# Moving transposes, ternary weights and row moments into the second half of an attention stage

**Profiler page.** The page is one execution under the profiler, slowest core; times in us unless marked ns, Lnnn a source line. Parts: engine busy times, 40 slices in busy tenths (PEclk is TensorE's granted clock), DMA queues, the critical chain, the costliest instruction groups (busy, mean ns, idle before and its releaser), DMA issues.

```text
span 1852.9 us, 46157 instructions
## 1 busy us (share of the span) xinstructions
PE 1819.6 (98%) x20555; PEld 1337.8 (72%) x20564; DVE 1022.5 (55%) x2447; ACT 750.9 (41%) x1147; POOL 53.6 (3%) x45
## 2 busy tenths in 40 slices
PE   7999999999999999999999999999999999999998
PEld 6777777777777777777777777777777776565544
DVE  5454545454555555555555464646464544664886
ACT  4243434343434343434334343434342432435465
POOL 0000000000000000000000000000000002161000
PEclk9999999999999999999999999999999999999999
DMA  7020201010101010101011011101110104433000
GB/s 209 1 72 10 73 2 59 24 58 16 58 25 58 16 47 28 55 28 47 27 55 28 24 50 33 50 24 50 33 50 24 50 4 155 158 125 109 2 18 29
DMA packets 76660, 91.74 MB, mean 50 GB/s; under 512 B 36656, under 2 KB 53040, under 8 KB 74800
## 3 DMA queue, kind: packets, MB, share of 16 engines
q1 hardware_dynamic: 76464, 88.80, 15.4%
HBM read 83.52 MB, written 4.19 MB: 47 GB/s over the span
## 4 chain that ended last, share of the span: by engine, by line
PE 95%; DVE 2%; issue 1%; ACT 1%; DMA 0%; SPq 0%; DVEq 0%
PE PS L380 24%; PE PS L381 21%; PE PS L382 20%; PE PS L457 6%; PE PS L932 6%; PE PS L439 6%; PE PS L480 6%; PE PS L963 3%; PE PS L1006 1%; PE PS L1025 0%; PE PS L1056 0%; DMA c_raw<-in_ctx 0%; PE PS L1037 0%; DVE prob L671 0%; PE PS L998 0%
## 5 line engine op out<-in xcount | busy, mean ns | idle before, releaser
L380 PE MATMUL PS<-c_hi,wk_hi 128*128 128x512 f32 (+2 forms) x1024 | 375.3, 367 | 9.7 <-DVE c_lo L1678 9.7
L381 PE MATMUL PS<-c_lo,wk_hi 128*128 128x512 f32 (+2 forms) x1024 | 355.3, 347 | 0.0
L382 PE MATMUL PS<-c_hi,wk_lo 128*128 128x512 f32 (+2 forms) x1024 | 352.2, 344 | 0.2 <-issue 0.2
L542 ACT ACTIVATE kT<-PS,bk_col 128x512 f32<-128x512 f32 (+2 forms) x176 | 111.2, 633 | 532.3 <-PE PS L382 532.3
L380 PE MATMUL PS<-wv_hi,c_hi 128*128 128x512 f32 x768 | 314.2, 409 | 0.6 <-DVE kT L544 0.6
L671 DVE CUSTOM_DVE_ANT_0 prob<-PS,nmask,nmax 128x402 f32<-128x402 f32 x384 | 221.2, 632 | 155.8 <-issue 155.8
L381 PE MATMUL PS<-wv_lo,c_hi 128*128 128x512 f32 x768 | 305.3, 398 | 0.0
L382 PE MATMUL PS<-wv_hi,c_lo 128*128 128x512 f32 x768 | 301.1, 392 | 0.0
L380 PEld LDWEIGHTS PS<-c_hi,wk_hi 128*128 128x128 f32 x1024 | 192.9, 188 | 114.3 <-issue 54.0
L600 ACT ACTIVATE prob<-prob,nmax 128x1608 f32<-128x1608 f32 x128 | 208.4, 1632 | 18.1 <-DVE nmax L671 18.1
L382 PEld LDWEIGHTS PS<-c_hi,wk_lo 128*128 128x128 f32 x1024 | 193.2, 189 | 23.0
(11 more groups left out here) (195 smaller groups left out, 1823.8 us busy)
## 6 DMA issues: line engine op xcount, KB each, us to landing
c_raw<-in_ctx SPq DMA_DIRECT2D x31, 1024.0 KB, 5.4
c_raw<-in_ctx SPq DMA_DIRECT2D x16, 644.0 KB, 4.7
c_raw<-in_ctx SPq DMA_DIRECT2D x18, 512.0 KB, 4.1
raw<-in_w_gate SPq DMA_DIRECT2D x2, 2048.0 KB, 10.2
raw<-in_w_up SPq DMA_DIRECT2D x2, 2048.0 KB, 7.9
raw<-in_w_down SPq DMA_DIRECT2D x2, 2048.0 KB, 8.3
pair_raw<-in_ctx SPq DMA_DIRECT2D x16, 128.0 KB, 3.1
x_n<-in_x SPq DMA_DIRECT2D x1, 2048.0 KB, 12.3
```

The lines of the kernel that those rows point to most:

```text
L380: pe.matmul(psum, lh, rh, start=(i == 0), stop=False)
L381: pe.matmul(psum, lh, rl, start=False, stop=False)
L382: last = pe.matmul(psum, ll, rh, start=False, stop=(i == n - 1))
L542: ins = eng.activation(dst, src, ACT.Identity, bias=bk_col[:, g:g + 1])
```

**Timings so far.**

| What | Before |
|---|---|
| Time, median of 3 runs | 1854.23 us (1853.67 to 1854.74) |
| Profiled execution | 1855.1 us, its span 1852.9 us |
| TensorE (PE) busy, whole span | 1819.6 us (98%) |
| VectorE (DVE) busy, whole span | 1022.5 us (55%) |
| ScalarE (ACT) busy, whole span | 750.9 us (41%) |
| 1697.00 to 1709.00, the turn between the halves | PE 10.37, DVE 5.65, ACT 5.00 us busy |
| 1709.00 to 1738.55, steps of the second half | PE 27.80, DVE 23.11, ACT 9.03 us busy |
| 1738.55 to 1755.20, up to the first gate product | PE 16.59, DVE 15.85, ACT 6.80 us busy |

**Computes.**

```python
# x: (16, 64, 512), 16 heads of 32; ctx: (16, 1601, 512)
x = x + xattn(layernorm(x), ctx)            # about nine tenths of the time
x = x + attn(layernorm(x))                  # self-attention, 64 rows per batch
x = x + ffn(layernorm(x))

def attn(h):                                # after q, k, v (with rotary factors) per head
    p = softmax(q @ k.T / sqrt(32))
    return (p @ v) @ wo.T + bo

def ffn(h):                                 # bitlinear(a, w) = act_quant(a) @ weight_quant(w).T
    gate = silu(bitlinear(h, w_gate))
    return bitlinear(gate * bitlinear(h, w_up), w_down)

def weight_quant(w):                        # ternary weights
    scale = 1 / clip(mean(abs(w)), 1e-5)
    return clip(round(w * scale), -1, 1) / scale

def act_quant(a):                           # per row, 8 bits
    scale = 127 / clip(max(abs(a), axis=-1), 1e-5)
    return clip(round(a * scale), -128, 127) / scale
```

**Patch.** In each half the output tiles are turned as soon as their own steps are divided: tile 0 ahead of the first half's last weighing, tiles 4, 5 and 6 ahead of the second half's, tile 7 after the product of tile 4. The scores of the first two steps of the second half come directly behind the first half's last weighing. The mean of the down weights and their four ternary quarters are made within the second half's steps, and the moments of rows 0 to 3 are taken one row at a time. `pT2` gets buffers of its own for each half; ScalarE's copy of tile 4 waits for the last weighing, because it writes over that half's values.

```diff
-        pT2 = [last_quarter.put(f"pT2_{i}", [P, 4, P]) for i in range(2)]
+        pT2 = [[last_quarter.put(f"pT2_{i}", [P, 4, P]) for i in range(2)],
+               [Area(bias_at + 2 * 4 * D).put("pT2_2", [P, 4, P]), late.put("pT2_3", [P, 4, P])]]
...
-        TAIL += [("o", p, "act") for p in GROUPS[1]] + [("z", p, "dve") for p in GROUPS[1]]
+        TAIL += [("o", p, "act") for p in GROUPS[1][0:3]] + [("z", 4, "dve"), ("o", RT - 1, "act")]
+        TAIL += [("z", p, "dve") for p in GROUPS[1][1:4]]
...
-                if i in (GROUPS[0][0], GROUPS[1][0]):
-                    pe.wait_ge(o2_taken, STEPS // 2 * (i // 4 + 1))
+                pe.wait_ge(o2_taken, STEPS // 2 * (i // 4) + 5 + i % 4)
...
-                self_scores(first // 2)
+                if u == 0:
+                    self_scores(first // 2)
...
             attend(0, [("v", p) for p in GROUPS[1]])
+            fill2(pe, "o", 0)
             self_weigh(STEPS // 2 - 1)
-            fill2(pe, "o", 0)
+            self_scores(STEPS // 4)
             fill2(pe, "o", 1)
             fill2(pe, "o", 2)
             fill2(pe, "o", 3)
             fill2(pe, "w", 2)
             attend(1, [("z", p) for p in GROUPS[0]])
+            for kind, i, _ in TAIL[ALONE:ALONE + 3]:
+                fill2(pe, kind, i)
             self_weigh(STEPS - 1)
-            for kind, i, _ in TAIL[ALONE:-4]:
+            for kind, i, _ in TAIL[ALONE + 3:-4]:
                 fill2(pe, kind, i)
...
-                if i == 0:
-                    act.wait_ge(pv2_done, STEPS // 2)
+                if i in (GROUPS[0][0], GROUPS[1][0]):
+                    act.wait_ge(pv2_done, STEPS // 2 * (i // 4 + 1))
...
-            for p in GROUPS[1]:
+            for p in GROUPS[1][0:3]:
                 act_empty(act, "o", p)
             layernorm_sqrt(act, GROUPS[0], r2, ln3_step, ln3_sqrt)
+            act_empty(act, "o", RT - 1)
...
+                    if u and st == first:
+                        total_weights(2)
+                        mean_weight(2)
                     if st - first >= 2:
                         take_output2(st - 2)
+                    if u and st - first in (1, 2, 4, 6):
+                        ternary(2, (1, 2, 4, 6).index(st - first))
                     if st - first in (3, 5, 7):
                         m = (st - first) // 2 - 1
                         dve_empty(dve, "z" if u else "v", m if u else 4 + m)
-                        if u:
-                            ternary(2, m)
+                        if u and m:
+                            layernorm_moments(dve, [m - 1], added_rows("z"), x_res, st2, ln3_step)
...
-            total_weights(2)
-            mean_weight(2)
             attend(1)
             take_output2(STEPS - 2)
             dve_empty(dve, "z", 3)
+            layernorm_moments(dve, [2], added_rows("z"), x_res, st2, ln3_step)
             take_output2(STEPS - 1)
-            ternary(2, 3)
...
-            layernorm_moments(dve, GROUPS[0], added_rows("z"), x_res, st2, ln3_step)
+            layernorm_moments(dve, [3], added_rows("z"), x_res, st2, ln3_step)
```

More of the change, by code:

```diff
@@ L1056, in self_weigh @@
                             mm = pe.matmul(PS[S * i:S * i + S, 4 + par, q * (DK + 1):(q + 1) * (DK + 1)],
-                                           pT2[st % 2][keys, q, S * i:S * i + S],
+                                           pT2[u][st % 2][keys, q, S * i:S * i + S],
                                            v2[keys, u, 2 * j + i, 4 * octet + q, :], start=True, stop=True)
@@ L1154, in attend @@
                             act.wait_ge(pv2_done, t - 1)
-                        act.activation(pT2[t % 2][:, :, :].rearrange("p q c -> p (q c)"), PS[:, 2 + t % 2, :],
+                        act.activation(pT2[u][t % 2][:, :, :].rearrange("p q c -> p (q c)"), PS[:, 2 + t % 2, :],
                                        ACT.Copy).then_inc(pT2_ready, 1)
```

**Predicted.** TensorE was taken to set the pace, with only its waits to shorten. Gains of 1.2 + 0.5 + 0.1 us (smaller waits) less 1.9 gave -0.1, so no change: 1854.0 us, 8 times in 10 between 1852.4 and 1855.6.

**After the run.** New time over old: 1.0019, so close to no change.

The changed kernel took 1857.9 us (median of 20 runs, 1854.26 to 1863.35), the kernel before beside it 1854.74 us (20 runs, 1852.11 to 1857.36): a ratio of 1.0019, interval 1.0013 to 1.0025. It is slower by 3.2 us, outside the range of the forecast. The execution profiled after took 1856.92 us, 1.0 us less than the median, so its trace explains one of the quicker runs.

What follows compares the result with a forecast made beforehand.

Steps and rivals of the forecast that it cites:

- The 1.2 us counted as won at the turn between the halves: At the turn, TensorE's waits of 0.92 and 0.29 us nearly vanish; the second half starts 1.2 us earlier.
- That a ternary quarter costs 1.22 + 0.69 us: On VectorE, one ternary pair costs 1.22 + 0.69 = 1.91 us; three now stand between maxima of pairs of steps.
- The last turning comes 1.9 us later than the new schedule would allow: In step 6 TensorE has no output products to run meanwhile, so the last turning comes 1.9 us later.
- The 0.5 us counted as won at the end: At the second half's end, waits of 0.45 and 0.78 us go, one of about 0.7 us comes: 0.5 us won.
- That TensorE has products to run beside the quarters of steps 2 and 4: In steps 2 and 4 of the second half, TensorE runs output products during the ternary pairs; no cost counted there.
- The strongest way to the other side: Ternary pairs in steps 2 and 4 also hold up the next scores, about 1.3 us each: 1857; no separate chance given.

**Why the prediction was wrong.**

The prediction was 1854.0 us, no change, between 1852.4 and 1855.6; the kernel took 1857.9 us, a ratio of 1.0019 (1.0013 to 1.0025) to the kernel before.

**The main cause** is where the four ternary quarters of the down weights were put on VectorE. With the quarters in their old places and everything else of the change kept, the kernel took 1851.4 us, 2.2 us less than the kernel before. With the quarters moved and nothing else of the change, it took 1856.9 us, 3.3 us more than the kernel before. The place in step 6 costs by itself, and so do those in steps 1, 2 and 4 together. The quarter in step 6 stands between the two maxima of the last pair of steps, where TensorE has no output product left to run: with all quarters in their old places but this one, the kernel took 1857.7 us, 4.4 us more than the kernel before. With only this one put back to its old place, and the others left in steps 1, 2 and 4, it took 1856.1 us, 2.5 us more than the kernel before (ratio 1.0008, 1.0000 to 1.0017) and 4.7 us more than with all four in their old places.

Two steps of the prediction failed. It took every quarter at 1.22 + 0.69 us and so put the one in step 1 at nothing; that one took 3.00 + 2.36 us beside GpSimd and undid the gain at the turn, by a wait of 1.12 us. And it had no term for the clock, which cost 1.5 us behind the wait in step 6. Step by step, with steps counted from 0 within the second half:

- **The 1.2 us counted as won at the turn between the halves were won.** The trace has 1.3 us: the first turning of the second half comes 9.15 us after the weighing that both traces share, before 10.43.
- **That a ternary quarter costs 1.22 + 0.69 us failed for the one that ran beside GpSimd.** The sum took the length from a trace in which GpSimd had finished scaling, and it gave the quarter in step 1, ahead of the maximum of step 2, no cost. That one now took 3.00 + 2.36 us while GpSimd's four passes took 9.23 in place of 7.81. Step 2's turning waited 1.12 us, and the 1.3 us were gone before step 4. At 1.91 us the quarter would have ended at 1710.5 (an estimate), ahead of step 2's scores at 1711.8: what cost was its length beside GpSimd. The Trainium skill, page "SBUF — State Buffer", section "Who interferes with whom", says that VectorE in its faster two-port modes and GpSimd lock a pair of ports against each other for a whole instruction, and that the later one waits. The trace fits: the first pass grew by 1.78 us, a little less than one GpSimd pass of 1.98, and in the three traces in which no quarter overlapped GpSimd all took 1.22 and 0.69 again. Which mode the passes ran in, no trace here names.
- **"The last turning comes 1.9 us later than the new schedule would allow" was right in size:** TensorE waited 1.82 us, the same in a second trace. But the balance set the 1.2 us of the turn against it, which had been lost in step 2.
- **The 0.5 us counted as won at the end were about right:** the waits of 0.24, 0.45 and 0.78 us went, one of 0.78 us for the copy of tile 4 came, 0.7 us won.
- **That TensorE has products to run beside the quarters of steps 2 and 4 was right** in the changed kernel: behind them the turnings of steps 3 and 5 came without a wait.
- **What the sum had no term for is the clock.** Behind the wait of 1.82 us TensorE's granted clock was 0.50, 1.2 GHz, for about 3.4 us, and the turning, weighing and product there took 1.5 us more than before. In the second trace of the same kernel the clock was 0.50 from 1732 to 1738. A lower clock was the rule: the mean clock was under 1.000 in 17 of 20 runs of the changed kernel, against 5 of 32 and 7 of 21 runs of the kernel before. The changed kernel's three runs at 1.000 took 1854.3 to 1855.6 us, while its median was 1857.9. The Trainium skill, page "TensorE: Matmul & The Clock Gate", Part 1, says that the array's clock is held at half unless recent activity releases it. The trace agrees: half and full are the two levels here, and the fall follows the idle stretch.
- **The strongest way to the other side**, that the quarters in steps 2 and 4 hold up the next scores too, at 1857, came near the time by luck: in the changed kernel neither held up anything. It is no idle thought, though: in the trace with only the last quarter put back, the quarter of step 2 fell beside GpSimd, took 1.26 + 2.27 us, and held up the next scores by 1.02 us.

In the first trace the terms add up: 1.3 won at the turn, 1.3 lost in step 2, 1.85 in step 6, 1.5 to the clock, 0.7 won at the end, 2.65 us in all; the stretch from a weighing that both traces share to the first gate product grew by 2.61, from 54.59 to 57.20.

The two costs don't add up: as long as a quarter stands in step 6, freeing the others from GpSimd won nothing. With one quarter in step 6 and none beside GpSimd the kernel took 1857.7 us (ratio 1.0021) and the changed kernel 1856.0 (1.0018) on the same chip. With all four behind GpSimd's work, in steps 3 to 6, each took its short time, and the kernel took 1860.2 us, with waits of 0.70 and 2.50 us ahead of turnings.

One part stays open. The traces explain the runs that were traced, and several of these were quick ones. With only the quarters moved, the one traced run had the wait of 1.83 us, kept the full clock and took 1853.2 us, while the median was 1856.9. With the quarter of step 6 alone put back the clock was still under 1.000 in 8 of 11 runs, and its trace showed half clock only near 1675, ahead of the changed steps. Where the slower runs lost the clock, and why more often than the kernel before, was not seen. That the clock makes up the rest of the medians is argued from their mean clocks, not shown. The traces also differ ahead of anything that was changed: the first scores of the self-attention start between 1670.8 and 1673.6 us, a spread nearly as large as the effect, so a single trace's time is no measure of its kernel.

**What to carry to other kernels.**

Work moved onto an engine "with time to spare" is paid where the engine that sets the pace has nothing else to run; look for the step whose filler is missing, here the last but one, and put nothing there. Take the length of a moved operation from a stretch in which the same neighbours run as in its new place. A wait of two microseconds on TensorE can cost more than itself: behind one of 1.82 us the lower clock took another 1.5. And read one trace as one run: where the median lies microseconds above it, the trace does not explain the median.

**What the runs showed of the hardware.**

- TensorE's granted clock fell to 0.50 behind a wait of 1.82 us in both traces of the changed kernel, and behind waits of 2.45 and 2.50 us in two others. It did not always follow: with the quarters alone moved, the traced run had a wait of 1.83 us and kept the full clock; 9 of that kernel's 11 runs had a mean clock under 1.000.
- Shorter waits can stand ahead of a fall too. All eight traces have a wait ahead of the first scores of the self-attention, near 1672 us. The clock fell behind it in three: in two of the seven with 1.36 us, the kernel before among them, and in the one with 1.56 us.
- A ternary quarter is two passes of VectorE. Beside GpSimd's scaling the first took up to 2.5 times and the second up to 3.4 times as long (3.00 for 1.22 us, 2.36 for 0.69), and GpSimd's four passes took 9.23 for 7.81 us.
